# Zero-tile products of TensorE at the edges of stages, and an earlier place for D's products in Mamba

### Which function is being tuned?

```python
x = L0_attn_x
x = x + 0.5 * _L0_ffn_ref(_layernorm(x), ...)     # 64 experts of width 88, 8 of them per token, and a shared one
x = x + _L0_attn_ref(_layernorm(x), ...)          # two Mamba layers, state 16, inner width 256
x = x + 0.5 * _L0_ffn_ref(_layernorm(x), ...)
x = x + 0.5 * _L1_ffn_ref(_layernorm(x), ...)     # two layers: window attention, 8 heads of 64, then GEGLU of 341
x = x + _L1_attn_ref(_layernorm(x), ...)          # a cell with sigmoid gates and a scan over time
x = x + 0.5 * _L1_ffn_ref(_layernorm(x), ...)

# in a Mamba layer
h = dA * h + (dt_t * u_t)[:, :, None] * B_t[:, None, :]
y = jnp.einsum('bdn,bn->bd', h, C_t)
...
y = ys.transpose(1, 0, 2) + u * Dskip
y = y * jax.nn.silu(z)
```

### What was edited?

A tile `still` of 128x512 zeros in bf16 is set once. `keep_busy` multiplies it with the identity into a bank that nobody reads at that time, a given number of times, and signals nothing. It is called in every kind of stage: ahead of waits of TensorE and after its last product. In Mamba the two products with D's diagonal are issued after C's first broadcast and before B's third and fourth, where they were after both. The products of the reference are unchanged in number and operands.

```diff
--- before.py
+++ after.py
@@ -152,6 +152,7 @@
                 pe.wait_ge(squared.sem, squared.at(s + 1))
                 pe.matmul(ps[:, PIECES + s, 0:W], lhsT=pr.mean[:, :], rhs=sq[:, piece[s]], start=True,
                           stop=True).then_inc(var.sem, 1)
+            keep_busy(pr, pe, 7, 7)
 
         @block.scalar
         def _(act):
@@ -187,6 +188,12 @@
 
         for s in (centered, squared, var, logged, inv, normed):
             s.end()
+
+
+def keep_busy(pr, pe, bank, times):
+
+    for _ in range(times):
+        pe.matmul(pr.psum[:, bank, :], lhsT=pr.ident_b[:, :], rhs=pr.still[:, :], start=True, stop=True)
 
 
 def build_spread(pr, dve):
@@ -507,6 +514,7 @@
                             down_product(j - LAG)
                 for j in range(CHUNKS - LAG, CHUNKS):
                     down_product(j)
+                keep_busy(pr, pe, 2, 3)
 
             @block.scalar
             def _(act):
@@ -741,19 +749,19 @@
                                    stop=(k == HALF - 1), skip_group_check=True)
                 mm.then_inc(dbl.sem, 1)
 
+                keep_busy(pr, pe, DBL + 1, 6)
                 pe.wait_ge(szd.sem, szd.at(HALF))
                 pe.wait_ge(bc_low.sem, bc_low.at(1))
                 spread_b(0)
                 spread_b(1)
                 spread_c(0)
-                spread_b(2)
-                spread_b(3)
-
                 pe.wait_ge(conv.sem, conv.at(TAPS[-1]))
                 pe.wait_ge(diag_built.sem, diag_built.at(1))
                 for f in range(HALF):
                     pe.matmul(ps[:, Y + f, :], lhsT=diag[:, f, :], rhs=u[:, f, :], start=True, stop=False,
                               skip_group_check=True)
+                spread_b(2)
+                spread_b(3)
                 for n in range(DS):
                     if n + 4 < DS:
                         spread_b(n + 4)
@@ -786,6 +794,7 @@
                     pe.wait_ge(squared.sem, squared.at(s + 1))
                     pe.matmul(ps[:, VAR + s, 0:WP], lhsT=pr.mean[:, :], rhs=sq[:, piece[s]], start=True,
                               stop=True).then_inc(var.sem, 1)
+                keep_busy(pr, pe, DT + 1, 10)
 
             @block.scalar
             def _(act):
@@ -1063,9 +1072,11 @@
                         pe.matmul(ps[:, bank[s], 0:W], lhsT=part(name), rhs=xp[:, piece[s]], start=True,
                                   stop=True).then_inc(step.sem, 1)
                 for s in range(PIECES):
+                    keep_busy(pr, pe, IN[s], 4)
                     pe.wait_ge(cod.sem, cod.at(s + 1))
                     pe.matmul(ps[:, IN[s], 0:W], lhsT=part("w_out"), rhs=co[:, piece[s]], start=True,
                               stop=True).then_inc(outp.sem, 1)
+                keep_busy(pr, pe, BETA[0], 3)
 
             @block.scalar
             def _(act):
@@ -1393,6 +1404,7 @@
                     if p == LAST:
                         last.then_inc(wod.sem, 1)
 
+                keep_busy(pr, pe, TURN, 4)
                 pe.wait_ge(padded.sem, padded.at(1))
                 pe.wait_ge(shifted.sem, shifted.at(1))
                 pe.wait_ge(shifted_b.sem, shifted_b.at(1))
@@ -1436,6 +1448,7 @@
                 weigh(3)
                 out_product(2)
                 out_product(3)
+                keep_busy(pr, pe, TURN, 3)
 
             @block.scalar
             def _(act):
@@ -1823,19 +1836,23 @@
                     if c == C - 1:
                         last.then_inc(dn.sem, 1)
 
+                keep_busy(pr, pe, UP[3], 5)
                 for s in range(HALVES):
                     pe.wait_ge(shifted.sem, shifted.at(s + 1))
                     pe.wait_ge(shifted_b.sem, shifted_b.at(s + 1))
                     pe.matmul(ps[:, CENTER[s], 0:W], lhsT=pr.center[:, :], rhs=h2[:, half[s]], start=True,
                               stop=True).then_inc(cent.sem, 1)
+                keep_busy(pr, pe, UP[3], 1)
                 for s in range(HALVES):
                     pe.wait_ge(squared.sem, squared.at(s + 1))
                     pe.matmul(ps[:, VAR[s], 0:W], lhsT=pr.mean[:, :], rhs=sq[:, half[s]], start=True,
                               stop=True).then_inc(var.sem, 1)
+                keep_busy(pr, pe, UP[3], 5)
                 for u in range(HALVES * C):
                     up_product(u)
                 for u in range(HALVES * C):
                     down_product(u)
+                keep_busy(pr, pe, UP[3], 4)
 
             @block.scalar
             def _(act):
@@ -1936,6 +1953,7 @@
         pr.XN = pr.sb("XN", [P, T])
         pr.ident = pr.sb("ident", [P, P])
         pr.ident_b = pr.sb("ident_b", [P, P], BF16)
+        pr.still = pr.sb("still", [P, T], BF16)
         pr.mean = pr.sb("mean", [P, P])
         pr.center = pr.sb("center", [P, P])
         pr.heads = pr.sb("heads", [P, P])
@@ -2002,6 +2020,7 @@
             @block.vector
             def _(dve):
                 dve.memset(pr.eps[:, :], LN_EPS)
+                dve.memset(pr.still[:, :], 0.0)
                 dve.wait_ge(const_in, 16 * len(needed))
                 dve.tensor_tensor(pr.center[:, :], pr.ident[:, :], pr.mean[:, :], ALU.subtract)
                 dve.tensor_copy(pr.ident_b[:, :], pr.ident[:, :]).then_inc(const_ready, 1)
```

### What did one profiled run look like?

How to read it: one execution, slowest core, us unless ns; L and a number is a source line. 1 busy time by engine, 2 the same in 40 slices (tenths; PEclk the granted TensorE clock), 3 DMA queues, 4 the chain that set the end, 5 groups by cost and what they waited for, 6 DMA issues and landing times. The chain is left out here.

```text
span 719.3 us, 9738 instructions; the slowest of 8 cores (708.2 to 719.3 us)
## 1 busy us (share of the span) xinstructions
PE 607.1 (84%) x3128; PEld 402.3 (56%) x3128; DVE 505.7 (70%) x837; ACT 440.2 (61%) x1059; POOL 398.6 (55%) x376
## 2 busy tenths in 40 slices
PE   5899999878877987799999869868987689878986
PEld 3577786323332332467788646546666456665665
DVE  2887877599956999388797676657665446565655
ACT  5477776555526552557777656854684646854765
POOL 1589997257604863158999654545452044514532
PEclk9999999769997899699999989979997889999997
DMA  6910000200000000300000060000000000000000
GB/s 162 336 55 1 0 1 0 80 0 1 0 1 0 0 0 1 118 0 1 1 1 1 7 229 1 1 1 0 2 1 2 18 1 1 2 1 1 1 3 15
DMA packets 4306, 18.88 MB, mean 26 GB/s; under 512 B 1312, under 2 KB 1952, under 8 KB 2848
## 3 DMA queue, kind: packets, MB, share of 16 engines
q1 hardware_dynamic: 4256, 18.27, 7.8%
HBM read 18.01 MB, written 0.26 MB: 25 GB/s over the span
## 5 line engine op out<-in xcount | busy, mean ns | idle before, releaser
L575 POOL TENSOR_TENSOR hlm<-hm,hhm 128x512 fp32r<-128x512 f32 x90 | 123.1, 1368 | 1.1 <-ACT hhm L532 1.0
L525 ACT ACTIVATE sgm<-banks 128x512 f32<-128x512 f32 x92 | 54.9, 597 | 51.5 <-PE banks L451 51.3
L908 POOL TENSOR_TENSOR dBu_mamba<-dtu_mamba,Bs_mamba 128x1024 f32<-128x1024 f32 x30 | 70.4, 2351 | 25.5 <-ACT Bs_mamba L808 22.8
L447 PE MATMUL banks<-xhm,wghm 128*128 128x512 f32 x184 | 76.1, 413 | 4.2 <-DVEq L301 3.5
L305 DVE TENSOR_TENSOR gum<-banks,sgm 128x512 f32<-128x512 f32 x88 | 60.5, 688 | 24.9 <-ACT sgm L525 24.8
L451 PE MATMUL banks<-xlm,wghm 128*128 128x512 f32 x184 | 75.3, 409 | 0.0
L448 PE MATMUL banks<-xhm,wglm 128*128 128x512 f32 x184 | 74.9, 407 | 0.0
L923 DVE TENSOR_TENSOR_SCAN hs_mamba<-banks,dBu_mamba 128x1024 f32<-128x1024 f32 x32 | 72.9, 2282 | 0.5 <-ACT banks L827 0.3
L313 DVE TENSOR_TENSOR hm<-banks,gum 128x512 f32<-128x512 f32 x88 | 59.6, 681 | 8.5 <-POOL hlm L575 5.9
L769 PE MATMUL banks<-ffn_raw,ident 128*128 128x512 f32 x128 | 64.7, 632 | 0.0
L1478 ACT ACTIVATE Prf<-banks,nbf,cqf 128x128 f32<-128x128 f32 x128 | 57.1, 475 | 11.1 <-DVE nbf L1659 11.1
(11 more groups left out here) (263 smaller groups left out, 1553.2 us busy)
## 6 DMA issues: line engine op xcount, KB each, us to landing
expert_raw<-in_experts SPq DMA_DIRECT2D x7, 1152.0 KB, 15.0
ffn_raw<-in_ffn SPq DMA_DIRECT2D x2, 2069.0 KB, 8.3
rot<-in_consts SPq DMA_DIRECT2D x2, 1024.0 KB, 8.5
mamba_w<-in_mamba SPq DMA_DIRECT2D x2, 696.0 KB, 5.0
expert_raw<-in_experts SPq DMA_DIRECT2D x2, 192.0 KB, 4.0
expert_raw<-in_experts SPq DMA_DIRECT2D x1, 384.0 KB, 5.8
cell_w<-in_cell SPq DMA_DIRECT2D x1, 321.5 KB, 3.0
X<-in_x SPq DMA_DIRECT2D x1, 256.0 KB, 2.6
```

Of the source, the lines that this page charges most:

```text
L447: pe.matmul(ps[:, bank, :], lhsT=wgh[:, s, at:at + P], rhs=xh[:, :], start=True, stop=False)
L525: act.activation(sg[:, q % 2, :], ps[:, 2 + q % 2, :], ACT.Silu).then_inc(silu.sem, 1)
L575: pool.tensor_tensor(hl[:, j % RING, :], h[:, j % HRING, :], hh[:, j % RING, :].bitcast(F32), ALU.subtract).then_inc(low.sem, 1)
L908: pool.tensor_tensor(dBu[:, slot, :, :], dtu[:, :, :], Bs[:, slot, :].unsqueeze(1).to_broadcast([P, HALF, T]), ALU.mult).then_inc(driven.s ...
```

### How fast was the old version?

| | before |
|---|---|
| median of 3 runs | 721.17 us (717.43 to 749.25) |
| the profiled execution: time, span of its slowest core | 721.15 us, 719.3 us |
| spans of the 8 cores | 708.2 to 719.3 us |
| TensorE products busy | 607.1 us, 84% |
| VectorE busy | 505.7 us, 70% |
| ScalarE busy | 440.2 us, 61% |
| GpSimd busy | 398.6 us, 55% |

### Faster or slower?

Run time went down by 1.1%.

| | before | after |
|---|---|---|
| median | 721.17 us (717.43 to 749.25) | 713.37 us (711.8 to 714.3) |
| ratio after to before, 95% interval | | 0.9888 (0.9856 to 0.992) |
| profiled execution: time, span of its slowest core | 721.15, 719.3 us | 711.8, 710.0 us |
| spans of the 8 cores, middle of them | 708.2 to 719.3, 712.6 us | 705.3 to 710.0, 706.9 us |

The kernel is 1.1% faster, 8 us. The slowest core of the profiled execution gained 9.3 us, the middle of the cores only 5.7. Over 30 executions of before and 5 of after the two means lie closer together: the slowest core gained 7.3 us (718.5 to 711.2), the middle one 5.9 (713.5 to 707.6).

What follows compares the result with a forecast made beforehand. Bound by TensorE at its lower level at stage edges, and by VectorE, ScalarE and GpSimd inside stages. Terms sum to 19 us; two thirds counted, 13 us, less 1 us for delays: 709 us, range 698 to 719.

Steps and rivals of the forecast that it cites:

- Feed-forwards: Four feed-forwards: cold up, centring and variance products made warm, 1.5 us each, 6 us.
- Attention: Four attention stages open with as many cold products as the feed-forwards: 4 us to gain.
- Mamba: Two layers: warm rank products and D's products, much hidden behind ScalarE and VectorE; 2.5 us a layer, 5 us.
- the rank products: In Mamba: 4.89 us at the low level, half of that when warm, much of the gain hidden.
- The earlier place of D's products: In Mamba: counted within the gain of 2.5 us a layer; D's products took 3.78 us at the low level.
- Norms, experts and cell: Norms, the second experts stage and the cell: 4 us to gain together.
- Fillers that delay work: Over all stages 1 us taken off; five before the up products lose nothing warm, 1 us cold.
- The feared 728 us: Clock stays low despite fillers, which delay about a dozen waiting products by 0.5 to 1 us each; slower given 0.05.

### Why was the prediction right, and which steps of it missed?

The forecast was 709 us in a range of 698 to 719, 12 us less, from TensorE at its high level at the edges of stages. Measured: 713.37 us, 8 us less, ratio 0.9888. The mechanism was right, and the size half as large again as what was measured. The parts of the forecast add up to 19 us; it counted two thirds of them, 13 us, and took off 1 us for delays. Below, each part stands with its full size and with what was counted of it.

**The main cause is the fillers' work, which keeps TensorE's granted clock high at the start of stages.** With the same fillers cut from 512 to 2 columns the kernel took 718.6 us (ratio 0.9983, 0.9951 to 1.0015) and the clock fell back to 0.918 on its slowest core, from 0.964. With all fillers and the old order of D's products it took 712.1 us; with the new order alone 719.54 us (0.9973 to 1.001). The Trainium skill ("TensorE: Matmul & The Clock Gate", "What's actually happening") says that the low level is the default and that activity releases it. By that rule, the trace agrees where TensorE was kept active: behind ten fillers and 0.78 us of idle time the first four passes of the second Mamba layer took 1.95 us on all 8 cores. Without them, after 2.93 us of idle time, they took 3.75 us on four cores of the kernel before and 1.95 us on the other four, so idle time of that length made the low level possible and not certain.

**Feed-forwards, forecast 6 us (4 of them counted), measured 3.8.** Their sum fell from 60.3 to 56.6 us by the medians of the cores. The products did get as fast as counted, 0.12 us a piece. But a feed-forward then waits for ScalarE's gelu, VectorE and GpSimd, and one of the four (13.4 us) had little low clock to lose. The four fillers at its end, 1.04 us, outlast VectorE's last write and hold the next stage back by 0.4 us, which the norm behind it shows (4.39 to 4.79 us). With the feed-forwards' fillers alone the kernel took 717.17 us.

**Attention, forecast 4 us (2.7 of them counted), measured 1.7** by medians (+0.2, -0.4, -0.8, -0.6). Which waits kept it from more was not looked into.

**Mamba, forecast 5 us (3.3 of them counted), evenly in both layers.** The size was near on the slowest core only, and there by luck, since the picture was wrong. By medians the two layers gained nothing (159.0 us before, 159.3 after). Slowest core against slowest core they took 4.5 us less (165.4 and 160.9), 3.5 of it in the second layer. The forecast saw the gain in the rank products (those that make dt) and in D's products. In the second layer the rank products took 3.60 us on a core that started low and 3.85 on one that did not, and D's products ran low on both. Nor do the rank products halve: on core 7's first layer they took 4.89 us at the low level and, in the changed kernel, 3.85 at the high one. The difference lies in the input products ahead of them, whose first four passes took 3.75 us instead of 1.95. A second layer that starts at the low level takes 82.0 us and one that does not 78.2. Before, four of eight cores had it at 82.0, the slowest core among them, which had lost time in the first one as well (83.3 and 82.1 us). The time of a kernel is that of its slowest core, so the end of this lottery is worth more than the medians tell. With the sixteen fillers of each Mamba layer taken out and nothing else changed the kernel took 716.4 us against 712.1; this contains the norm behind Mamba (1.1 us) and the second experts stage (0.8 us) too.

**The earlier place of D's products,** credited with a part, gave nothing to the whole: 712.1 us without it and 713.37 with it where the fillers are, and 719.54 us with it alone. It was not without effect. With it alone all eight cores had a second Mamba layer of 78.4 to 78.5 us and the norm behind it fell by 1.1 us, but the first Mamba layer, attention, the third feed-forward, the cell and its norm took longer, and the mean clock stayed at 0.92 to 0.94.

**The first Mamba layer got no faster: 79.0 before and 80.8 after.** Most of the 1.8 us is a later start. The layer's first product came 0.3 us after the end of the norm before and 1.6 us after it in the kernel with the change, in the medians of the cores, and there it waited for the weights on every core (core 2 before, core 4 after):

```profile
126.95 1.96 PE L719 MATMUL banks<-XN,mamba_w 128*128 128x512 f32 x4 [2.12 <-PEq L129]
```

```profile
131.40 1.98 PE L727 MATMUL banks<-XN,mamba_w 128*128 128x512 f32 x4 [3.04 <-DMA mamba_w<-in_mamba]
```

The landing of the weights had a median of 6.5 us on the slowest core against 5.0. Why they came later was not tested, and the start varies without the change as well: with fillers in the feed-forwards alone, which leaves everything ahead of this place as it was, the median was 1.0 us. The loop over the states is not the cause in the medians, 51.3 us from first scan to last in both. But no filler lies where the scan starts, and the clock falls there, 14 to 27 us into the layer, on every core of every version. D's products at the low level used to fall in this time; now, on three of the eight cores, the low stretch reaches further into the loop, which took 52.8 to 53.0 us there, against at most 52.1 before. On core 7 after (TensorE, then VectorE):

```profile
153.76 3.78 PE L777 MATMUL banks<-ffn_raw,ident 128*128 128x512 f32 x4
...
158.62 3.78 PE L777 MATMUL banks<-ffn_raw,ident 128*128 128x512 f32 x4
...
163.31 1.22 DVE L949 TENSOR_TENSOR ffn_raw<-hs_mamba,banks 128x1024 f32<-128x1024 f32 x1 [0.90 <-PE banks L722]
```

The sums over states took 3.78 us instead of 1.98, C's broadcast came behind them, and VectorE, which bounds the loop, waited 0.90 us for it. With the old order and all fillers the layer's median was 79.7 us, with a start as late (1.6 us) and a loop of 51.0 us.

**Norms, experts and cell, forecast 4 us (2.7 of them counted), measured 0.8: this is the step that failed.** The norms gave 1.6 and the cell 0.7, but the second experts stage took 1.5 us more on every core. The forecast had counted it among the gains. Without the seven fillers in the norm in front, which make its early gate products quicker, the stage took 110.2 us again. With them GpSimd's subtractions meet VectorE's routing steps, and a step of 0.42 us took 0.97 (both at the same place on core 3). The Trainium skill ("SBUF — State Buffer", "Who interferes with whom") says that VectorE and GpSimd share one pair of ports by an exclusive lock, and that a VectorE instruction with two inputs in SBUF contends with a GpSimd instruction that reads there. Both instructions are of that kind, and the lengths agree with it; that it is this port and not another cause of waiting was inferred from the overlap.

**Fillers that delay work, counted at 1 us in all:** they cost 0.4 us behind a feed-forward, and 1.2 us where they meet a low clock, as in the kernel without Mamba's fillers, where the seven of the norm behind it took 2.85 us instead of 1.67. The feared 728 us did not come, since the clock did rise.

### What carries over to other kernels?

If TensorE idles for some microseconds between stages, read the granted clock at the stage's start on every core: a low stretch there lands on some cores only, and the slowest pays. Judge such a change by all cores and several executions, since part of the difference between two profiles is which cores drew a low start. Filling the gap with work of no effect pays if the next stage waits for TensorE, and the place and number of fillers must fit the gap, since they outlast it at the low level and also behind a stage's last product. Before counting a faster head as gain, look at what the earlier products release, here GpSimd beside VectorE's chain.

### What did the runs show of the hardware?

- The granted clock is a matter of work and not of instructions: 179 products of 512 columns raised the slowest core's mean from 0.916 to 0.964, and 179 of 2 columns left it at 0.918.
- A product of zeros counts as work: all fillers multiply zeros by the identity.
- The second Mamba layer had two durations before, 78.2 and 82.0 us, with the same instructions on cores side by side. The idle time of TensorE ahead of it was 2.93 to 2.94 us on all of them; its first products took 1.95 us on four cores and 3.75 on the other four.
- A VectorE step on two SBUF tensors took 0.97 us instead of 0.42 beside a GpSimd subtraction, and the subtraction 0.94 instead of 0.73.
